# First FFN and QKV projections of a macaron block in one program block

## The edit

The block of `project` is gone. Its engine programs become functions that `ffn_first` calls inside its own block, after its own work. The normed x1 is written to a tile `xn` from the tile in which the FFN sums its output, so x1 isn't read back for it; it is still stored for `attend`. The moments of the first 512 columns are taken ahead of the last down products' end, those of the others after each output. The square root and its inverse are taken for two tiles at a time. The first four `w_qkv` pieces are loaded ahead of the last stores of x1, their high part is made on ScalarE and their low part on VectorE (before: GpSimd); the low parts of the other pieces stay on GpSimd. The buffers for pieces are 3 instead of 4. ScalarE makes the high parts of pieces 4 to 7 after the last copy of x. Loads of rope and pieces 4 to 11 follow the stores. The flag row is loaded at the end on GpSimd's queue. In the down products the last matmul of each token tile moves directly behind that tile's others.

```diff
@@ the projections, as functions that the block of ffn_first calls @@
+def qkv_tiles(nc):
...
+        wt1 = m.sb("wt1", [P, 2, DK, COLS], F32R)
+        rope = m.sb("rope", [P, NT, 2 * HD])
+        straight = m.sb("straight", [P, 2, COLS])
+        crossed = m.sb("crossed", [P, 2, COLS])
+        qs = m.sb("qs", [P, 2, 2, COLS], F32R)
+        m.sb("under_hidden", [P, 312])
+        xt = m.sb("xt", [P, NT, 2, DK, P], F32R)
+        wt0 = m.sb("wt0", [P, 2, DK, COLS], F32R)
+        wnat = m.sb("wnat", [P, 3, 2, COLS])
+        xn = m.sb("xn", [P, NT, D])
+    return QkvTiles(qa, ka, va, consts, (wt0, wt1), rope, straight, crossed, qs, xt, wnat, xn)
...
+    WB = 3
+    PT, PQ, PR = (4, 5), (6, 7, 0), (1, 2, 3)
+    XN = (0, 2, 3, 1)
...
+    def after_low(eng, n):
+        after(eng, s_wlo_first, min(n, PER))
+        after(eng, s_wlo, n - PER)
+    def load_piece(sp, c):
+        turn, k2 = divmod(c, PER)
+        g = GROUPS[turn]
+        after_low(sp, c - WB + 1)
+        sp.dma_start(wnat[:, c % WB, :, :],
+                     d["w_qkv"][2 * k2 * P:2 * (k2 + 1) * P, g * COLS:(g + 1) * COLS].rearrange("(k p) c -> p k c", p=P))\
+            .then_inc(s_w[c % WB], 16)
+    def load_first(sp):
+        for c in range(PER):
+            load_piece(sp, c)
+    def load_rest(sp):
+        sp.dma_start(rope[:], d["rope"].rearrange("(t p) r -> p t r", p=P)).then_inc(s_rope, 16)
+        for c in range(PER, PIECES):
+            load_piece(sp, c)
+        for name in ("ident", "later", "edge", "older", "flag"):
+            sp.dma_start(consts[name], d[name]).then_inc(s_const, 16)
+        sp.wait_ge(s_const, 80)
+    def gpsimd(pool):
+        def w_lo(c):
+            pool.wait_ge(s_whi, c + 1)
+            pool.tensor_tensor(weights(c)[1], wnat[:, c % WB, :, :], weights(c)[0].bitcast(F32), ALU.subtract).then_inc(s_wlo, 1)
+        def rotated(i):
+            pool.wait_ge(s_rd, i + 1)
+            cols = slice(0, width(i))
+            pool.tensor_tensor(straight[:, i % 2, cols], straight[:, i % 2, cols], crossed[:, i % 2, cols], ALU.add).then_inc(s_qr, 1)
+        for ones in (slice(0, HD), slice(2 * HD, 3 * HD)):
+            pool.memset(va[:, :, :, ones], 1.0).then_inc(s_ones, 1)
+        for c in range(PER, 2 * PER):
+            w_lo(c)
+        for i in range(len(ITEMS)):
+            if i in LAST_PIECES:
+                for c in LAST_PIECES[i]:
+                    w_lo(c)
+            rotated(i)
+            pool.dma_start(ka[96:128, i, :], d["keyrows"]).then_inc(s_rows, 16)
+        pool.wait_ge(s_stored, 16 * 2 * NT)
+        pool.wait_ge(s_xn, NT)
+        pool.dma_start(qa[96:97, :, :, :].rearrange("p g h n -> p (g h n)"), d["flagrow"]).then_inc(s_rows, 16)
+        pool.wait_ge(s_rows, 16 * (NKV + 1))
...
+        act.activation(tmp[:, 0:1], ident[:, 0:1], ACT.Sqrt).then_inc(s_warm, 1)
+        for c in range(PER):
+            w_hi(c)
+        deviation(0, 2)
+        x_hi(0)
+        deviation(2, 4)
+        for t in range(1, NT):
+            x_hi(t)
+        for c in range(PER, 2 * PER):
+            w_hi(c)
+        for i in range(len(ITEMS)):
+            if ITEMS[i][1] == KV:
+                v_out(i)
+            if i + 1 in LAST_PIECES:
+                for c in LAST_PIECES[i + 1]:
+                    w_hi(c)
+            if i == NT:
+                act.wait_ge(s_stored, 16 * 2 * NT)
+            q_hi(i)
+    def moments(dve, seq, t, half):
+        ins = dve.bn_stats(out=stats[:, t, half, :], in_=x[:, t, half * 512:(half + 1) * 512])
+        if half == 1:
+            seq.link(ins)
+            seq.link(dve.bn_aggr(out=mv[:, t, :], in_=stats[:, t, :, :]))
+    def first_low(dve):
+        for c in range(PER):
+            dve.wait_ge(s_whi, c + 1)
+            dve.tensor_tensor(weights(c)[1], wnat[:, c % WB, :, :], weights(c)[0].bitcast(F32), ALU.subtract).then_inc(s_wlo_first, 1)
+    def spread(dve, a, b):
+        if a == 0:
+            dve.wait_ge(s_warm, 1)
+        dve.tensor_scalar(var[:, a:b], mv[:, a:b, 1], EPS, None, ALU.add).then_inc(s_var, 1)
+    def invert(dve, seq, a, b):
+        dve.wait_ge(s_sd, b // 2)
+        inverse_root(dve, seq.link, rstd[:, a:b], var[:, a:b], tmp[:, a:b])
+    def norm(dve, t):
+        dve.tensor_scalar(xn[:, XN[t], :], x[:, t, :], mv[:, t, 0:1], rstd[:, t:t + 1], ALU.subtract, ALU.mult).then_inc(s_xn, 1)
+    def x_lo(dve, t):
+        for half in range(2):
+            dve.wait_ge(s_hi, 2 * t + half + 1)
+            ks = slice(half * 4, half * 4 + 4)
+            dve.tensor_tensor(xt[:, t, 1, ks, :], ps[:, PT[half], :].rearrange("p (k n) -> p k n", k=4),
+                              xt[:, t, 0, ks, :].bitcast(F32), ALU.subtract).then_inc(s_lo, 1)
...
+        dve.wait_ge(s_rope, 16)
+        for i in range(len(ITEMS)):
+            rotate(i)
+            if i - 1 == NT:
+                dve.wait_ge(s_stored, 16 * 2 * NT)
+            if i:
+                q_lo(i - 1)
...
+        for t in range(2):
+            x_turn(t)
+        for i in range(len(ITEMS)):
+            pe.wait_ge(s_lo, 2 * ITEMS[i][0] + 2)
+            products(i)
+            if i + 2 < NT:
+                x_turn(i + 2)
+            if i:
+                q_turn(i - 1)
+        q_turn(len(ITEMS) - 1)
+    return Projection(load_first, load_rest, gpsimd, scalar, moments, first_low, spread, invert, norm, x_lo, vector, tensor)
+def ffn_first(nc, tag, x_dram, y_dram, d, w_dram, tiles):
     tokens = SEQ
     TM = tokens // P
...
@@ -215,6 +525,8 @@
         def last_unit(g):
             return max(n for n in range(UP_UNITS, UNITS) if group_of(n) == g)
+        qkv = projection(nc, ctx, tiles, ident, res, ps, stats, mv, var, rstd, tmp, d, s_store)
         block = ctx.enter_context(nc.Block())
@@ -291,7 +603,9 @@
                     load_again()
                 if n == UP_UNITS + PAIRS + 5:
                     store_y(0)
+            qkv.load_first(sp)
             store_y(1)
+            qkv.load_rest(sp)
             for i in range(SLOTS):
                 sp.wait_ge(s_saved[i], 16 * [slot(n) for n in range(UNITS)].count(i))
             sp.wait_ge(s_store, 16 * 2 * TM)
@@ -307,6 +621,9 @@
             pool.memset(xa[96:128, :].bitcast(F32), 0.0).then_inc(s_rows, 1)
             pool.wait_ge(s_rows, 1)
             pool.memset(xa[96:98, :].bitcast(F32), -1.0).then_inc(s_rows, 1)
+            pool.wait_ge(s_out, 2 * TM)
+            qkv.gpsimd(pool)
         @block.scalar
         def _(act):
@@ -361,6 +678,11 @@
                     chain(i, NL // 2 + k)
                     if i + 1 < NCHUNK:
                         chain(i + 1, k)
+            act.wait_ge(s_lo, UNITS)
+            for i in range(SLOTS):
+                act.wait_ge(s_saved[i], 16 * [slot(n) for n in range(UNITS)].count(i))
+            qkv.scalar(act)
         @block.vector
         def _(dve):
@@ -538,7 +860,32 @@
                 if 0 <= n - UP_UNITS - PAIRS - 2 < TM // 2:
                     two = 2 * (n - UP_UNITS - PAIRS - 2)
                     outputs(0, (two, two + 1))
-            outputs(1, range(TM))
+            dve.wait_ge(s_y, TM)
+            for t in range(TM):
+                qkv.moments(dve, seq, t, 0)
+            qkv.first_low(dve)
+            def finish(t):
+                outputs(1, (t,))
+                dve.wait_ge(s_y, TM + t + 1)
+                qkv.moments(dve, seq, t, 1)
+            finish(0)
+            finish(1)
+            qkv.spread(dve, 0, 2)
+            finish(2)
+            qkv.invert(dve, seq, 0, 2)
+            qkv.norm(dve, 0)
+            qkv.norm(dve, 1)
+            finish(3)
+            qkv.spread(dve, 2, 4)
+            qkv.x_lo(dve, 0)
+            qkv.invert(dve, seq, 2, 4)
+            qkv.norm(dve, 2)
+            qkv.x_lo(dve, 1)
+            qkv.norm(dve, 3)
+            qkv.x_lo(dve, 2)
+            qkv.x_lo(dve, 3)
+            qkv.vector(dve)
         @block.tensor
         def _(pe):
@@ -599,14 +946,13 @@
                         for hi, wi in ((0, 0), (0, 1), (1, 0)):
                             ins = pe.matmul(out, ht[:, hi, j, t * P:(t + 1) * P], w[wi][:, jj, :],
                                             start=(j == 0 and hi == 0 and wi == 0), stop=False)
-                ins.then_inc(s_use, 1)
-                if q == PAIRS - 1:
-                    if h == 0:
-                        pe.wait_ge(s_ilo, 2)
-                        pe.wait_ge(s_llo, 5)
-                    for t in range(TM):
-                        pe.matmul(ps[:, OUT_BANKS[h][t], :], ha[:, t * P:(t + 1) * P], dnb[:, h * HALF:(h + 1) * HALF],
-                                  start=False, stop=True).then_inc(s_out, 1)
+                    if t == TM - 1:
+                        ins.then_inc(s_use, 1)
+                    if q == PAIRS - 1:
+                        if h == 0 and t == 0:
+                            pe.wait_ge(s_ilo, 2)
+                            pe.wait_ge(s_llo, 5)
```

(179 more changed lines are left out.)

240 lines of the change are left out of this document (removed).

## The computation

```python
# x: (4, 512, 1024); w_up, w_down: 4-bit codes with one scale per 64 values, hidden width 2752
x = x + 0.5 * ffn(layernorm(x))       # ffn: relu(x @ w_up + b + lora) @ w_down + b + lora
x = x + attention(layernorm(x))       # q, k, v = x @ wq.T, x @ wk.T, x @ wv.T; rope; 32 heads, 8 for k and v;
                                      # causal, top-8 chunks of 16 keys, first 128, last 128; @ wo.T
x = x + 0.5 * ffn(layernorm(x))
```

## Where the time went without the edit

| | |
|---|---|
| median of 3 runs | 680.0 us (679.59 to 680.25) |
| profiled execution | 680.64 us |
| its span (slowest core, core 2) | 678.9 us |
| spans of the 8 cores | 669.2 to 678.9 us |
| mean granted TensorE clock of core 2 | 0.930 |
| TensorE busy | 593.9 us, 87% |
| VectorE busy | 492.3 us, 73% |
| ScalarE busy | 426.3 us, 63% |
| GpSimd busy | 102.2 us, 15% |

### Its profile

How to read it: one execution, slowest core, us unless ns; L and a number is a source line. 1 busy time by engine, 2 the same in 40 slices (tenths; PEclk the granted TensorE clock), 3 DMA queues, 4 the chain that set the end, 5 groups by cost and what they waited for, 6 DMA issues and landing times. The chain is left out here.

```text
span 678.9 us, 8647 instructions; the slowest of 8 cores (669.2 to 678.9 us)
## 1 busy us (share of the span) xinstructions
PE 593.9 (87%) x3312; PEld 469.9 (69%) x3312; DVE 492.3 (73%) x827; ACT 426.3 (63%) x443; POOL 102.2 (15%) x97
## 2 busy tenths in 40 slices
PE   0497999999999999980589829999999799999997
PEld 0375777877788888860468616655658599998886
DVE  5989999999979999712634948788827756555542
ACT  5679998999969999601347873565663244444430
POOL 0000000000000000003553713454751000000000
PEclk9787999999999999995589965899999799999999
DMA  8953353443687554407540012111125435555541
GB/s 250 315 204 124 155 202 140 184 187 155 217 258 245 194 211 175 157 31 226 191 141 9 8 47 85 63 34 32 62 62 167 156 125 160 169 170 162 188 146 62
DMA packets 31593, 99.60 MB, mean 147 GB/s; under 512 B 4240, under 2 KB 5392, under 8 KB 31200
## 3 DMA queue, kind: packets, MB, share of 16 engines
q1 hardware_dynamic: 31136, 98.50, 42.7%
q0 software_dynamic: 416, 0.56, 0.4%
HBM read 72.83 MB, written 26.21 MB: 146 GB/s over the span
## 5 line engine op out<-in xcount | busy, mean ns | idle before, releaser
L319 ACT ACTIVATE f_wf<-f_wf 128x2048 f32<-128x2048 f32 (+1 forms) x144 | 244.4, 1763 | 13.2 <-DVE f_wf L435 12.2
L569 PE MATMUL f_ps<-f_xt,f_hilo 128*128 128x512 f32 x528 | 126.3, 396 | 4.2 <-DVE f_hilo L458 4.2
L600 PE MATMUL f_ps<-f_hilo,f_ht 128*128 128x512 f32 x528 | 120.6, 389 | 0.0
L569 PEld LDWEIGHTS f_ps<-f_xt,f_hilo 128*128 128x128 f32 x528 | 100.7, 191 | 28.3 <-DVE f_hilo L458 4.6
L600 PEld LDWEIGHTS f_ps<-f_hilo,f_ht 128*128 128x128 f32 x528 | 99.1, 188 | 21.1
L762 DVE TENSOR_TENSOR f_hilo<-f_wf,f_hilo 128x1024 fp32r<-128x1024 f32 x44 | 53.9, 1225 | 41.2 <-ACT f_hilo L851 41.2
L902 PE MATMUL f_ps<-f_xt,f_hilo 128*128 128x256 f32 x528 | 67.6, 284 | 0.0
L851 ACT ACTIVATE f_hilo<-f_wf 128x1024 fp32r<-128x1024 f32 x44 | 46.4, 1055 | 32.1 <-PE f_ps L927 31.7
L902 PEld LDWEIGHTS f_ps<-f_xt,f_hilo 128*128 128x128 f32 x528 | 65.7, 191 | 0.2
L927 PE MATMUL f_ps<-f_hilo,f_ht 128*128 128x512 f32 x264 | 62.4, 395 | 0.0
L927 PEld LDWEIGHTS f_ps<-f_hilo,f_ht 128*128 128x128 f32 x264 | 49.3, 188 | 11.7
(11 more groups left out here) (172 smaller groups left out, 817.0 us busy)
## 6 DMA issues: line engine op xcount, KB each, us to landing
f_wf<-codes SPq DMA_DIRECT2D x44, 512.0 KB, 4.8
weights<-f_wf SPq DMA_DIRECT2D x44, 512.0 KB, 2.8
f_wf<-weights SPq DMA_DIRECT2D x44, 512.0 KB, 3.4
qk_wnat<-w_qkv SPq DMA_DIRECT2D x12, 512.0 KB, 5.2
at_wnat<-w_o SPq DMA_DIRECT2D x8, 512.0 KB, 3.9
f_under_h<-x SPq DMA_DIRECT2D x4, 512.0 KB, 9.0
f_under_x<-x SPq DMA_DIRECT2D x1, 2048.0 KB, 12.4
x<-f_under_x SPq DMA_DIRECT2D x8, 256.0 KB, 2.9
```

The costliest lines, as they stand in the source:

```text
L319: act.activation(chunk(i), chunk(i), ACT.Prelu, scale=scale, bias=bias, alpha=alpha).then_inc(s_chain, 1)
L569: pe.matmul(out, w[wi][:, k, :], xt[:, xi, k, :], start=(k == 0 and wi == 0 and xi == 0), stop=False)
L600: ins = pe.matmul(out, ht[:, hi, j, t * P:(t + 1) * P], w[wi][:, jj, :], start=(j == 0 and hi == 0 and wi == 0), stop=False)
```

## Forecast, written ahead of the run

The turn from the first FFN to the projections, 30.4 us of TensorE, was taken as the bound. The first product comes 21 us earlier, the wait for keys leaves 10 to 11 us: 669.5 us, range 664 to 674.5.

## Timing with the edit

The edit saved 1.2% of the run time.

The changed kernel takes 672.3 us (median of 9 runs) against 680.3 us before; ratio 0.988, interval 0.985 to 0.991, so 8 us less. The ratios leave out runs in which some cores ran slower at a lower granted clock, and where these were many (three of the six with ScalarE's high parts moved) the time given is the ratio times that of the kernel before.

The account below looks back on a forecast made before the run.

Parts of the forecast that it names:

- What was removed: Last FFN product to first product of k and v: without x1's trip and the block's end, 312.5 instead of 333.7 us.
- Two terms in it that cancel: Between FFN and projections: 2 to 3 us from last product to first norm, then 7.2 us from norm to product.
- What was given back: TensorE ahead of the first rotated keys' transposition: a wait of some 13 us, where it was 3.1.
- The sum: Whole kernel: 21 us earlier at the first product, 10 to 11 us left after the keys' wait, 669.5 us in all.
- the rest keeps its pace: After the keys' turn: later items are bound by TensorE and move as a whole, 10 to 11 us earlier.
- A smaller term: Ahead of the keys' turn: piece 7 loads only after piece 4's low, 5.2 us of load within the chain.
- The other side: End of projections: late flag row, store waits and low clock give back 12 us, 682 us; chance of slower 0.03.

## Looking back

### Why the prediction was right, and where it missed

The time fell by 8 us because two effects oppose each other: TensorE's gap between the last FFN product and the first product of k and v shrank by 20.1 us, and 9.2 us of that came back as a longer wait for the first rotated keys.

- **What was removed.** The forecast put the first product of k and v at 312.5 us instead of 333.7. It came at 312.4 on the slowest core; the gap behind the last FFN product fell from 28.9 to 8.8 us on average. That x1 now stays in SBUF is the larger single part: with x1 read back from DRAM, its moments taken behind that, and all else left as changed the gap is 19.4 us and the kernel takes 681.5 us, 0.2% more than before the change. With x1 kept and only the early load and split of the first pieces undone the gap is 12.6 us and the kernel takes 674.5 us.
- **Two terms in it that cancel.** The forecast added 2 to 3 us from the last product to the first norm and 7.2 us from there to the first product, as before. On the slowest core they were 4.0 and 5.6 us, so that the sum fits is in part luck. The first term was 2.2 to 2.4 us on four cores and 4.0 to 4.8 on the other four, where VectorE ended the low of the fourth early piece only 1.3 to 2.6 us ahead of the last product (3.7 to 4.5 on the others) and began the outputs late. With the early load and split undone it was 2.2 us on all eight. The second term shrank mainly because the first two norms took 1.53 us instead of 3.59.
- **What was given back.** The forecast had TensorE wait some 13 us for the first rotated keys. Their sum stands in GpSimd's order behind the four low parts of the next group's pieces (4 to 7), whose high parts ScalarE now makes only after its last x copy. TensorE waited 12.0 us (3.1 before), and the stretch from the first product to the turn of the keys, their transposition, grew from 17.1 to 26.3 us. This is the main reason that 20 us removed became 8 us of time. Shown by moving only ScalarE's four highs between its x copies: the wait is 3.1 us again and the kernel takes 660.7 us. Letting GpSimd add the keys of two items ahead of its lows gives 664.9 us, and 4.1 us of wait appear behind ScalarE's high of piece 7, ahead of the copy of v.
- **The sum.** 669.5 us was forecast and 672.3 measured, in the range. The forecast turned the keys 10 to 11 us earlier and moved all that follows as a whole, at its old pace. On average over the cores the keys did turn 10.3 us earlier (at 338.2 instead of 348.5: 20.1 us less 9.2, with the FFN's end 0.6 us later), but this too is in part luck. The forecast started from the slowest core of before, whose keys turned at 351.7, 3.2 us later than the mean, and it made the stretch from the first product to the turn 28 to 29 us long, some 2 us too much. The step that missed is that the rest keeps its pace: from the turn to the end the cores took 1.2 us longer on average, 0.8 of it up to the first scores. So the mean span fell by 9.1 us. The profiled execution fell by 10.8 us, from 680.64 to 669.88, but it was the second shortest of the nine, whose median gives 8.
- **A smaller term.** The wait was forecast as a chain through the load of piece 7, taken as 5.2 us, the median of all such loads. The terms of that chain add up to 12.7 us, which from the 329 us where it starts gives 341.7, just over the 340.5 to 341.5 stated. The piece was there 3.7 us after the first low had freed its buffer (331.0 by the spacing of the lows, to 334.7), and so its load was hardly part of the chain: GpSimd made three lows in a row and then idled for 0.2 to 0.7 us on the 8 cores before the fourth. The keys turned at 338.95 on the slowest core.
- **The other side.** The forecast's way to a slower kernel was the late flag row, the waits on stores and a lower clock behind the longer waits. From the turn of keys to the first scores the cores took 53.1 us against 52.3. With only the highs moved, and the flag row and the waits on stores as late as in the changed kernel, it was 52.2 us, so these cost nothing that shows. Of the 0.8 us some 0.4 goes with the clock, by the slowest core of each kernel: the first 24 matmuls behind the long wait took 7.56 us at a granted clock of 0.74, behind the short one before the change 7.12 us at 0.79.

Not tried: the single block alone, with x1 read back and the first pieces loaded late. Its share of the 9.5 us that it and the early split save together with x1 read back is open. If the shares simply add up it would be 5.8 us, an estimate: 9.5 less the 3.7 us by which the gap grew with the early split undone.

### What to carry to other kernels

When a stage is brought forward, follow each engine's own order of work to the first point at which it meets another's. In these traces an instruction waits behind those ahead of it on its engine, however ready its own operands are: the keys' sum had its operands at 329.2 us and ran at 338.2, behind four lows. The work of the next group (four high parts and four low parts) used to run between and beside the transposed copies of x. Put behind the last copy it held up the keys; put between the copies again it took the kernel from 672.3 to 660.7 us, more than the change itself had gained. And compare the slowest core's rows with those of the others before taking them into a sum: here its keys turned 3.2 us later than the mean, and only a second error of the other sign kept the sum close.

### What the runs showed of the hardware

A short wait can cost TensorE nearly as much clock as a long one. Windows of the changed kernel (core 3) and then of the kernel before (core 2), with busy time and count of each engine, granted clock, DMA share and GB/s: first the wait ahead of the keys' turn, then the 24 products behind it, then the next 24.

```profile
326.97:338.95 11.98, 0.01 (x1) 0.00 (x1) 2.74 (x8) 4.86 (x7) 10.03 (x6) 0.61 0.43 131
339.29:346.85 7.56, 7.56 (x29) 6.05 (x27) 1.57 (x5) 4.08 (x10) 1.44 (x3) 0.74 0.32 87
346.82:352.55 5.73, 5.73 (x30) 4.70 (x28) 2.61 (x8) 4.09 (x10) 1.30 (x2) 1.00 0.05 11
```

```profile
348.64:351.74 3.10, 0.00 (x1) 0.01 (x1) 2.74 (x8) 1.06 (x3) 0.85 (x3) 0.98 0.84 263
352.08:359.20 7.12, 7.12 (x29) 5.74 (x27) 1.57 (x5) 4.09 (x10) 1.28 (x3) 0.79 0.14 29
359.17:364.89 5.72, 5.72 (x30) 4.71 (x28) 2.61 (x8) 4.09 (x10) 1.30 (x2) 1.00 0.05 13
```

After 12 us of idleness (granted clock 0.61 in it) the products take 7.56 us, after 3.1 us (clock 0.98) 7.12, against 5.72 at the full clock. It isn't the same each time: with the keys added ahead of the lows, core 0 took 5.74 us for the 24 products behind a wait of 3.1 us, and 8.33 us behind one of 4.1. In the windows above the mean clocks of 0.74 and 0.79 are mixes of its two levels, 1.2 and 2.4 GHz. The Trainium skill, "TensorE: Matmul & The Clock Gate", section "What's actually happening", says that the gate follows how busy the array has been recently; the trace agrees, and shows the fall reaching into the work behind the wait.

VectorE also stood still for GpSimd. A small sum of the changed kernel (core 3) that had no GpSimd work beside it:

```profile
309.90 0.17 DVE L323 TENSOR_SCALAR f_var<-f_mv 128x2 f32<-128x2 f32 x1
```

The low of the kernel before (core 2) that ran beside its norms:

```profile
326.49 2.34 POOL L1068 TENSOR_TENSOR qk_wt<-qk_wnat,qk_wt 128x1024 fp32r<-128x1024 f32 x1 [2.97 <-ACT qk_wt L1095]
```

In the changed kernel the sum for the variance of 128x2 values took 1.25 us from 303.49 on while GpSimd's two memsets ran from 302.86 to 304.71; the same operation for the other two tiles took 0.17 us. Before, two norms that began at 326.51, 0.02 us behind one of GpSimd's lows, took 3.59 us, after, with GpSimd free, 1.53 us. The Trainium skill, "SBUF — State Buffer", section "Who interferes with whom", says that a tensor_scalar of VectorE in a two-port mode and a GpSimd instruction lock each other out, and that the second waits for all of the first. The trace agrees that it waits, and for longer than one instruction: the small sum began beside the first memset, which ended at 303.8, and ended at 304.74, 0.03 us behind the second. That the sum and the norms were in such a mode isn't shown by any run.
